# A decoder layer on eight cores: an attention projection split and reordered, and three diagonals of a selective scan moved to GpSimd

### What is the reference?

```python
# x: (4, 256, 256)
def L0_attn(x):                      # 16 heads of 16, on layernorm(x)
    scores = einsum('bhsd,bhtd->bhst', q, k) / sqrt(16)
    attn = einsum('bhst,bhtd->bhsd', softmax(scores), v)
    return einsum('bse,fe->bsf', attn, Wo)

def L1_attn(resid):                  # 512 channels, 16 states
    x = rmsnorm(resid) * norm_w
    skip = x @ W_skip.T
    x = silu(causal_conv4(x @ W_in.T) + conv_b)
    A = -exp(A_log)
    delta = softplus(x @ W_d1.T @ W_d2.T + b_d2)
    Bt, Ct = x @ W_Bm.T, x @ W_Cm.T
    # for each time t:
    h = exp(delta_t[:, :, None] * A) * h + (delta_t * x_t)[:, :, None] * Bt_t[:, None, :]
    y_t = einsum('ben,bn->be', h, Ct_t)
    y = (y + x * W_D) * silu(skip)
    return resid + y @ W_out.T
```

### Which lines change?

In the attention the second key projection's two halves are issued on the two sides of the first turned maxima, after the scores of heads 4 and 5, and two filler products are dropped. The second group's first transposed scores go ahead of the first group's values. On ScalarE the second group's first two exponentials and the addition of ones to the low keys come behind the copy of the values, and the first copies of gate and up weights move into the loop's first turn. In the scan stage the first z is converted first and the second behind the first low part; diagonals 1 to 3 of B are all made on GpSimd, ahead of the second product, once the first low part is there (before: diagonal 1 on VectorE, 2 and 3 on GpSimd around the second product). The second product is turned one unit later, the subtraction of its high part is issued behind the sums, the first unit's scans wait for one decay each, and the second delta is finished behind the first unit's scans.

```diff
--- before.py
+++ after.py
@@ -466,12 +466,11 @@
             scores(2, 3)
             second_projection(2, "wq1", 0)
             second_projection(2, "wq1", 1)
-            second_projection(3, "wk1", 0)
-            second_projection(3, "wk1", 1)
             scores(4)
             scores(5)
+            second_projection(3, "wk1", 0)
             turn_max(0)
-            nm.warm(eng, PJ, 2)
+            second_projection(3, "wk1", 1)
             scoresT(0, 0)
             scores(6)
             project_v(0)
@@ -485,9 +484,11 @@
                     scores(GH * g + 4)
                     scores(GH * g + 5)
                 if g == 1:
+                    scoresT(g, 0)
                     eng.wait_ge(v_sb, 1)
-                values(g - 1, (1, 1, 3)[g - 1])
-                scoresT(g, 0)
+                values(g - 1, (0, 1, 3)[g - 1])
+                if g > 1:
+                    scoresT(g, 0)
                 if g + 1 < G:
                     scores(GH * g + 6)
                     scores(GH * g + 7)
@@ -662,26 +663,30 @@
             high(3)
             exps(0, 0)
             exps(0, 1)
-            low_with_one(3)
             exps(0, 2)
             exps(0, 3)
             eng.wait_ge(v_ones, 1)
             eng.wait_ge(v_ps, TT)
             eng.activation(V1[:, :, :, 0:HD], M[:, :].rearrange("p (h n c) -> p h n c", h=TT, c=HD),
                            ACT.Copy).then_inc(v_sb, 1)
-            gate_high(0)
+            exps(1, 0)
+            exps(1, 1)
+            low_with_one(3)
             def keep_heads(k):
                 eng.wait_ge(xo_ps, k + 1)
                 eng.activation(xoT[:, k, :], PJ[:, k * S:(k + 1) * S], ACT.Copy).then_inc(xo_sb, 1)
 
             for g in range(1, G):
                 keep_outT(g - 1)
-                exps(g, 0)
-                exps(g, 1)
+                if g > 1:
+                    exps(g, 0)
+                    exps(g, 1)
                 if g == G - 1:
                     keep_heads(0)
                 exps(g, 2)
                 exps(g, 3)
+                if g == 1:
+                    gate_high(0)
                 if g < 2 * KD - 1:
                     gate_high(g)
             gate_high(2 * KD - 1)
@@ -1153,7 +1158,7 @@
     with ExitStack() as ctx:
         sb, ps = tiles_of(ctx, nc)
         UNITS, NB, LAG, ND = KE * NQ, 6, 3, 3
-        TURN_AT, HIGH_AFTER, LESS_AT, LOW_AFTER = {2: 1, 5: 2, 9: 3}, {2: 1, 6: 2, 10: 3}, {3: 1, 6: 2, 10: 3}, {3: 1, 7: 2, 11: 3}
+        TURN_AT, HIGH_AFTER, LESS_AT, LOW_AFTER = {3: 1, 5: 2, 9: 3}, {2: 1, 6: 2, 10: 3}, {3: 1, 6: 2, 10: 3}, {3: 1, 7: 2, 11: 3}
         DX_AFTER = {1: 2, 5: 3}
         LAST_Q = (NQ - 1) * NN
         LOGS_AFTER = {2: 2, 4: 3}
@@ -1267,12 +1272,11 @@
 
                 eng.wait_ge(cin_r, e + 2 if e else 1)
                 eng.tensor_scalar(cin[:, e, OWN, 0:KC - 1], cin[:, e, 0, P:], small.carry, None, ALU.mult).then_inc(pad_r, 1)
-            eng.wait_ge(bt_r, 1)
-            eng.wait_ge(diag_dve, 2)
-            diagonal(eng, 2).then_inc(diag_pool, 1)
+            eng.wait_ge(low_r, 1)
+            for q in (1, 2, 3):
+                diagonal(eng, q).then_inc(diag_pool, 1)
             eng.wait_ge(dl_r, 2)
             product(eng, 1).then_inc(dx_pool, 1)
-            diagonal(eng, 3).then_inc(diag_pool, 1)
             eng.wait_ge(c_in, 16)
             for k in range(UNITS - 1):
                 q = k % NQ
@@ -1359,13 +1363,16 @@
                 if k >= 2:
                     eng.wait_ge(h_r, k - 1)
                 if k == 0:
+                    eng.wait_ge(z_r, 1)
+                if k == 1:
+                    eng.wait_ge(z_act, 1)
+                if k == 0:
+                    eng.wait_ge(diag_dve, 1)
+                elif k < NQ:
+                    eng.wait_ge(diag_pool, k)
+                if k == 2:
                     eng.wait_ge(z_r, 2)
-                if k == 1:
                     eng.wait_ge(z_act, 2)
-                if k < 2:
-                    eng.wait_ge(diag_dve, k + 1)
-                elif k < NQ:
-                    eng.wait_ge(diag_pool, k - 1)
                 for a in range(2):
                     if q == 0:
                         eng.wait_ge((high_r, low_r)[a], e + 1)
@@ -1419,23 +1426,23 @@
             mm.then_inc(bt_ps, 1)
             z(2)
             z(3)
-            nm.warm(eng, SPARE, 4)
+            nm.warm(eng, SPARE, 3)
             turn(0)
             eng.wait_ge(w["m_out"][1], 16)
-            nm.warm(eng, SPARE, 5)
+            nm.warm(eng, SPARE, 2)
             finished = [NQ * e + 2 * NQ for e in range(KE - 1)]
             turned_after = (13, 14, 16)
             for k in range(UNITS + LAG):
                 if k < UNITS:
                     inputs(k)
-                if k in LESS_AT:
-                    less_high(LESS_AT[k])
                 if k < LAG:
                     nm.warm(eng, TR, (0, 3, 3)[k])
                 if k in TURN_AT:
                     turn(TURN_AT[k])
                 if k >= LAG:
                     sums(k - LAG)
+                if k in LESS_AT:
+                    less_high(LESS_AT[k])
                 if k in finished:
                     output(finished.index(k))
                 if k in turned_after:
@@ -1488,16 +1495,14 @@
 
             def logs(e):
 
-                if e == 0:
-                    eng.wait_ge(d2_ps, 1)
-                elif e == 1:
-                    eng.wait_ge(z_r, 1)
+                if e < 2:
+                    eng.wait_ge(d2_ps, e + 1)
                 else:
                     eng.wait_ge(z_act, 2)
                 if e >= 2:
                     eng.wait_ge(dl_r, e - 1)
                 tile = az[:, e % 2, :]
-                if e == 0:
+                if e < 2:
                     eng.activation(tile, Z[e], ACT.Abs, bias=small.b_d2[:, e:e + 1]).then_inc(az_r, 1)
                 else:
                     eng.activation(tile, delta[:, e, :], ACT.Abs).then_inc(az_r, 1)
@@ -1518,7 +1523,7 @@
                 e, q = k // NQ, k % NQ
                 at = e * NS + q * NN + n
                 op = eng.activation(dec[:, k % ND, n, :], delta[:, e, :], ACT.Exp, scale=A[:, at:at + 1])
-                if n == NN - 1:
+                if k == 0 or n == NN - 1:
                     op.then_inc(dec_r, 1)
 
             def decays(k, states=range(NN)):
@@ -1599,8 +1604,7 @@
 
             def keep_z(e):
                 eng.wait_ge(d2_ps, e + 1)
-                if e == 0:
-                    eng.wait_ge(az_r, 1)
+                eng.wait_ge(az_r, e + 1)
                 eng.tensor_scalar(delta[:, e, :], Z[e], small.b_d2[:, e:e + 1], None, ALU.add).then_inc(z_r, 1)
 
             def low(e):
@@ -1608,7 +1612,6 @@
                 eng.tensor_tensor(dxT[:, e, :, 1, :], TR[:, :].rearrange("p (k e) -> p k e", k=NBLK),
                                   dxT[:, e, :, 0, :].bitcast(F32), ALU.subtract).then_inc(low_r, 1)
 
-            keep_z(1)
             keep_z(0)
             eng.wait_ge(bt_ps, 1)
             eng.tensor_scalar(bT[:, :], TR[:, 0:NBLK * NS], 1.0, None, ALU.mult).then_inc(bh_r, 1)
@@ -1616,6 +1619,7 @@
             eng.tensor_tensor(bT[TB:P, :], TR[TB:P, 0:NBLK * NS], bT[TB:P, :].bitcast(F32), ALU.subtract).then_inc(bt_r, 1)
             def with_log(e):
 
+                eng.wait_ge(z_r, e + 1)
                 eng.wait_ge(lz_r, e + 1)
                 eng.scalar_tensor_tensor(delta[:, e, :], delta[:, e, :], 0.0, az[:, e, :], ALU.max, ALU.add).then_inc(dl_r, 1)
 
@@ -1626,25 +1630,29 @@
             eng.wait_ge(bt_r, 1)
             diagonal(eng, 0).then_inc(diag_dve, 1)
             low(0)
-            diagonal(eng, 1).then_inc(diag_dve, 1)
-            with_log(1)
+            keep_z(1)
 
             def gated(e):
                 eng.wait_ge(y_r, NQ * e + NQ)
                 eng.tensor_tensor(yT[:, e, :], Y[e % 2][:, 0:P], gate[:, e, :], ALU.mult).then_inc(yT_r, 1)
 
             for k in range(UNITS):
-                eng.wait_ge(dec_r, k + 1)
+                if k:
+                    eng.wait_ge(dec_r, NN + k)
                 eng.wait_ge(u_r, k + 1)
                 if k >= NB:
                     eng.wait_ge(y_r, k - NB + 1)
                 ins = U[k % 2][:, :].rearrange("p (t n) -> p n t", n=NN)
                 for n in range(NN):
+                    if k == 0:
+                        eng.wait_ge(dec_r, n + 1)
                     op = eng.tensor_tensor_scan(hb[k % NB][:, n, :], dec[:, k % ND, n, :], ins[:, n, :], 0.0, ALU.mult, ALU.add)
                     if k == UNITS - 1:
                         op.then_inc(scanned, 1)
                 if k < UNITS - 1:
                     op.then_inc(h_r, 1)
+                if k == 0:
+                    with_log(1)
                 if k % NQ == 2 and k >= NQ + 2:
                     gated(k // NQ - 1)
 
```

### What did one profiled run look like?

One profiled execution on the slowest core, in us unless ns is written; L12 is line 12 of the kernel. 1 busy time (PEld: TensorE's weight loads), 2 busy tenths in 40 slices (PEclk: granted clock), 3 DMA queues, 4 the chain that ended last, 5 costly groups with the idle time before them and its releaser, 6 DMA issues.

```text
span 191.8 us, 3692 instructions; the slowest of 8 cores (191.2 to 191.8 us)
## 1 busy us (share of the span) xinstructions
PE 175.7 (92%) x1315; PEld 154.8 (81%) x1315; DVE 151.2 (79%) x348; ACT 118.8 (62%) x257; POOL 65.4 (34%) x73
## 2 busy tenths in 40 slices
PE   7799999977879899999999799899999899999994
PEld 7588666557878799968846788899999698999993
DVE  1768579276868867987897999999999777999932
ACT  2464787993647635550478889997860069867330
POOL 4370356582210200003110299899996110000000
PEclk9999999999999999999999999999999999999999
DMA  5999999994000000000000500000444992000000
GB/s 149 245 322 331 330 319 333 341 334 182 2 0 3 0 0 0 3 0 0 2 0 5 181 38 2 3 2 0 100 149 125 309 289 102 0 3 0 0 0 27
DMA packets 5089, 20.31 MB, mean 106 GB/s; under 512 B 960, under 2 KB 1616, under 8 KB 3408
## 3 DMA queue, kind: packets, MB, share of 16 engines
q1 hardware_dynamic: 5072, 20.08, 33.0%
HBM read 19.94 MB, written 0.14 MB: 105 GB/s over the span
## 4 chain that ended last, share of the span: by engine, by line
PE 57%; DVE 23%; ACT 9%; issue 5%; POOL 3%; DMA 2%; DVEq 0%; POOLq 0%; ACTq 0%
PE m_y L1388 6%; PE m_u L1373 5%; ACT m_decay L1520 3%; DVE m_conv L1592 3%; PE a_m L438 2%; PE a_scoresT L426 2%; PE e_out L1759 2%; DVE s_won L1069 2%; DMA X<-in_x 2%; PE e_turned L1800 2%; PE e_out L1761 2%; PE e_out L1760 2%; PE s_gate_up L1016 2%; PE e_gate L1760 2%; PE e_gate L1761 2%
## 5 line engine op out<-in xcount | busy, mean ns | idle before, releaser
L1643 DVE TENSOR_TENSOR_SCAN m_h<-m_decay,m_u 128x256 f32<-128x256 f32 x64 | 37.7, 662 | 0.8 <-ACT m_decay L1520 0.5
L1520 ACT ACTIVATE m_decay<-m_deltaT,m_A 128x256 f32<-128x256 f32 x64 | 26.9, 498 | 1.5 <-DVE m_h L1643 1.4
L221 DVE TENSOR_TENSOR experts_low<-experts,experts_high 128x768 fp32r<-128x768 f32 (+1 forms) x26 | 22.7, 900 | 0.0
L214 ACT ACTIVATE experts_high<-experts 128x768 fp32r<-128x768 f32 (+1 forms) x30 | 22.0, 795 | 0.0
L1373 PE MATMUL m_u<-m_b_diag,m_dxT 128*128 128x256 f32 x128 | 19.7, 296 | 1.5 <-ACT m_deltaT L1547 0.8
L1281 POOL TENSOR_TENSOR m_h<-m_h,m_C 128x512 f32<-128x512 f32 x15 | 19.0, 1285 | 2.5 <-DVE m_h L1643 2.5
L1373 PEld LDWEIGHTS m_u<-m_b_diag,m_dxT 128*128 128x128 f32 x128 | 16.5, 190 | 2.4 <-ACT m_deltaT L1547 1.1
L1388 PE MATMUL m_y<-m_h,identity 128*128 128x128 f32 x128 | 16.5, 275 | 0.0
L1388 PEld LDWEIGHTS m_y<-m_h,identity 128*128 128x128 f32 x128 | 15.6, 192 | 0.1
L1907 DVE SCALAR_TENSOR_TENSOR e_act<-e_up,e_share,e_silu 128x96 f32<-128x96 f32 (+2 forms) x34 | 8.9, 318 | 4.1 <-ACT e_silu L1844 2.3
L622 ACT ACTIVATE a_probsT<-a_scoresT 128x512 f32<-128x512 f32 x16 | 8.7, 595 | 3.4 <-PE a_scoresT L426 3.3
(11 more groups left out here) (392 smaller groups left out, 501.8 us busy)
## 6 DMA issues: line engine op xcount, KB each, us to landing
experts<-in_experts SPq DMA_DIRECT2D x9, 1152.0 KB, 15.4
f_gate<-in_f_gate SPq DMA_DIRECT2D x1, 1024.0 KB, 10.2
f_up<-in_f_up SPq DMA_DIRECT2D x1, 1024.0 KB, 12.8
f_down<-in_f_down SPq DMA_DIRECT2D x1, 1024.0 KB, 14.8
m_C<-c_scratch SPq DMA_DIRECT2D x1, 1024.0 KB, 5.8
wq<-in_wq SPq DMA_DIRECT2D x2, 256.0 KB, 4.6
wk<-in_wk SPq DMA_DIRECT2D x2, 256.0 KB, 5.1
m_in<-in_m_in SPq DMA_DIRECT2D x1, 512.0 KB, 15.1
```

The source lines that it names most:

```text
L214: eng.activation(high[:, at], whole[:, at], ACT.Copy).then_inc(self.high_r, 1)
L221: eng.tensor_tensor(low[:, at], whole[:, at], high[:, at].bitcast(F32), ALU.subtract).then_inc({"dve": self.low_dve_r, "pool": self.low_po ...
L1520: op = eng.activation(dec[:, k % ND, n, :], delta[:, e, :], ACT.Exp, scale=A[:, at:at + 1])
L1643: op = eng.tensor_tensor_scan(hb[k % NB][:, n, :], dec[:, k % ND, n, :], ins[:, n, :], 0.0, ALU.mult, ALU.add)
```

### What were the times without the change?

| what | value |
| --- | --- |
| time, median of 3 runs (lowest to highest) | 194.14 us (193.66 to 194.2) |
| the profiled execution: its time, its span | 193.61 us, 191.8 us |
| spans of the 8 cores, granted TensorE clock | 191.2 to 191.8 us, 0.998 to 1.000 |
| busy: TensorE, VectorE, ScalarE, GpSimd | 92%, 79%, 62%, 34% |
| the 64 scans on VectorE (line 1643) | 37.7 us busy, 0.8 us idle before them |
| the 64 decays on ScalarE (line 1520) | 26.9 us busy, 1.5 us idle before them |

### What was expected?

The prediction took two in-order engines to set the pace, VectorE's scans waiting for ScalarE's decays in the scan stage and ScalarE's loop in the attention: 194.14 + 1.3 + 0.4, about 195.8 us, range 194.8 to 196.6.

### Did it help?

New time over old: 1.0118, so slower.

| | before | after |
| --- | --- | --- |
| time, median (lowest to highest) | 194.0 us (193.66 to 194.2) | 196.2 us (195.62 to 196.56) |
| ratio to before | 1 | 1.0118, 95% interval 1.0105 to 1.0131 |
| profiled execution: time, span of the slowest core | 193.61 us, 191.8 us | 196.35 us, 194.6 us |

What follows compares the result with a forecast made beforehand.

Steps and rivals of the forecast that it cites:

- The first scan starts 0.9 us earlier: Scan stage, VectorE: the first scan starts near 108.3 us, not 109.22, the second diagonal no longer standing ahead of it.
- The fourth unit 1.3 us later: Scan stage: the fourth unit's scans begin at 118.0 us instead of 116.72, behind ScalarE's copy of the turned product; +1.3 us.
- ended the product 7.1 us behind the low part: GpSimd, scan stage: low part ends at 107.5, then three diagonals (5.8) and the second product (1.3), ending at 114.6 us.
- its copy starts 1.2 us behind the product's end: TensorE turns the second product in 1.1 us, so ScalarE's copy of it starts at 115.8 us instead of 114.49.
- its 2.2 us: ScalarE, scan stage: the fourth unit's decays end 2.2 us behind the start of the turned product's copy, giving 118.0 us.
- the 1.3 forecast: Whole scan stage: +1.3 us, since whatever moves the fourth unit moves everything behind it.
- The attention costs 0.4 us through ScalarE's copies: Attention: work from ScalarE's early gaps returns in its loop, ahead of exponentials and the first output copy; +0.4 us left over.
- The turned maxima did come 0.6 us earlier: Attention: the turned maxima and the first turned scores come about 0.6 us earlier.
- the second pair of gate and up copies: ScalarE's attention loop: these copies, 0.63 us each, stand ahead of the third group's exponentials, which waited only 0.25 us.
- The sum: Whole kernel: 194.14 + 1.3 (scan stage) + 0.4 (attention), about 195.8 us; slower given a chance of 0.84.

### Why was the prediction right, and where its steps missed?

The prediction was 195.8 us, slower by 1.7; measured were 196.2 us, slower by 2.2.

**The main cause.** In the scan stage ScalarE's copy of the second block's turned product stands in its queue ahead of the fourth unit's decays. Of the three diagonals only the first changed engines; the second and third were made on GpSimd before, too. But the change put all three (5.80 us) ahead of that product and turned the product one unit later: counted from VectorE's copy of d1, which opens the stage, the product ended at 13.17 us instead of 10.76, and VectorE then stood 2.11 us in front of the fourth unit, 0.47 before. With the scan part of the change alone the kernel took 195.42 us against 194.0, 1.4 of the 2.2 us. With the product back ahead of the third diagonal, turned one unit earlier, and the subtraction of its high part back ahead of the sums, the last scan ended 46.43 us behind the copy of d1 at the full clock (47.93 with the change, 46.47 before), although all three diagonals stayed on GpSimd and the second delta stayed between the units. At the full clock, then, moving the first diagonal was not the loss, the order behind it was. In time, with three filler products in the attention in both kernels, these orders took the ratio to the kernel before from 1.0081 (1.0065 to 1.0097) to 1.0032 (1.0019 to 1.0046). The product's place and its turn were put back together, and no run parts them; by the trace of the changed kernel the late turn would have held the copy nearly as long by itself, as TensorE came to it only 0.45 us behind the product's end.

**The first scan starts 0.9 us earlier: right, 0.80 us.** It bought nothing: VectorE now finishes the second delta between the first two units, and the second unit began 10.10 us behind the copy of d1, 10.01 before. A gain at the head of a chain counts only as far as the next operation or wait that takes it back.

**The fourth unit 1.3 us later: short, 1.75 us.** The prediction ended the product 7.1 us behind the low part, and it ended 7.12 us behind. The missed step was to let the turn follow the product at once, so that its copy starts 1.2 us behind the product's end; it started 1.54 us behind. TensorE turned it behind the fourth unit's inputs, which waited 0.71 us for the second unit's scans, and those ended late because the second delta ahead of them took 0.95 us; the prediction had no such term between the first units. From the copy to the fourth unit's scans its 2.2 us held (2.21). The units behind gave back about 0.3 us, so the stage lost 1.46 us against the 1.3 forecast.

**The second delta is stretched by GpSimd's work.** It is a VectorE operation on two operands in SBUF, and with the change it took 0.95 to 0.96 us on every core, all of it beside a diagonal on GpSimd. The first block's delta, with GpSimd idle, took 0.42 to 0.43 us, and so did the second delta in the kernel before, where GpSimd's first diagonal began only 0.23 us behind its start, at 109.11 us on core 3, and left it unstretched:

```profile
108.88 0.42 DVE L1620 SCALAR_TENSOR_TENSOR m_deltaT<-m_deltaT,m_abs_z 128x256 f32<-128x256 f32 x1
```

Four scans beside GpSimd's diagonals, with one operand in PSUM, kept their 2.42 us. A second operation points the same way: VectorE's subtraction for 128x768 expert weights, with two operands in SBUF, took 0.94 to 0.99 us in all other places of both kernels, and 1.24 to 1.25 us where GpSimd made the next such subtraction beside it, as here on core 0 with the change:

```profile
38.38 1.25 DVE L221 TENSOR_TENSOR experts_low<-experts,experts_high 128x768 fp32r<-128x768 f32 x1
...
38.88 2.43 POOL L221 TENSOR_TENSOR experts_low<-experts,experts_high 128x768 fp32r<-128x768 f32 x1
```

The Trainium skill, SBUF — State Buffer, section "Who interferes with whom", says that a VectorE instruction with two SBUF inputs contends with a GpSimd instruction that reads SBUF, and one with at most one does not, outside the two-port modes; the 0.95 and 1.24 us of these operations and the unchanged scans agree with it. No run here gave the delta another operand or another time to prove it.

**The attention costs 0.4 us through ScalarE's copies: the wrong reason.** The turned maxima did come 0.6 us earlier, as forecast, and the second pair of gate and up copies did delay the second output copy by 0.6 us, but only 0.23 us of this reached the third group's exponentials and 0.13 us the attention's end: 28.59 against 28.46 us at the full clock. What the prediction left out is TensorE's clock.

With the addition of ones (0.81 us on ScalarE) ahead of the first output copy, TensorE waited 0.71 us for that copy, and behind this the granted clock fell from 2.4 to 1.2 GHz on four of eight cores; those took 29.6 to 29.85 us. No run moved that addition alone. The change also drops three filler products in the attention, one of them shortly ahead of this wait, but in the 2 us in front of the stretch with the wait TensorE was busy for 1.86 us, 1.90 before. Three filler products in the wait kept the full clock there and gave back 0.67 us (195.53 instead of 196.2). Over the profiled executions with the new attention the clock fell there on 10 of 32 cores without the fillers and on none of 16 with them; with the old attention it fell on none of 16. The Trainium skill, TensorE: Matmul & The Clock Gate, Part 1, says that the gate has these two states and follows how busy the array has been. The traces agree on the two levels, and in the attention the clock fell only where the wait stood open. But the 2 us with the wait were busy for 1.29 to 1.38 us on the cores that lost the clock and for 1.28 to 1.32 us on those that kept it: why one core keeps its clock and the next does not, no run here tells.

**The sum.** At the full clock the scan stage's 1.46 us and the attention's 0.13 us, less 0.15 us behind the scan, make 1.44 us; the kernel with the fillers in the attention's wait measured 1.53 us over the one before. The remaining 0.67 us is the clock in the attention, on the cores that then set the time. That the total came out near the forecast is in part luck: the clock's share stood where ScalarE's copies had been counted, 0.67 us that the prediction had no term for, beside 0.13 us instead of 0.4 for the copies. With the two orders of the scan and the fillers put in, the kernel took 194.31 us against 193.71, 0.32% over before (0.19 to 0.46%), and 193.98 to 194.11 us in the executions in which no core's mean clock was under 0.998. Of these 0.3 to 0.4 us 0.13 are the attention's; the rest was not traced. So the rest of the change gains nothing that can be measured.

**What stays open.** In the scan the clock fell too, on one core in the changed kernel and on three of eight with the two orders put back, behind TensorE's wait of 1.34 us for the diagonal that was moved to GpSimd. It cost 0.4 us in the first case and 1.2 us in the second, where the decays no longer covered it. Over the profiled executions it fell there on 7 of 48 cores with the new scan stage and on none of 16 with the old one. So the move itself may have a price through the clock (the change also drops four filler products ahead of the scan, so the wait is not its only candidate), and part of the 194.31 us with fillers and both orders, where it fell on no core of the profiled execution, may be chance. No filler was tried in that wait.

### What carries over to other kernels?

Before moving work to an idle engine, list what else that engine's queue feeds, and which in-order queue stands behind each of these: here a product that went behind one more diagonal, and was turned one unit later, held another engine's decays, through a copy. When one hold is taken away, look for the next one that it hid. And a short wait on TensorE has a price of its own when the clock falls behind it: compare the granted clock of every core by stage, not only the mean, before putting such a loss down to a queue.

### What was not expected of the hardware?

The same program with the same waits lost the clock on some cores and not on others in one execution, at 1.0 to 1.3 us each, and the slowest core sets the time. A VectorE operation with two SBUF operands took 0.95 us beside GpSimd's diagonals instead of 0.42, another 1.24 us instead of 0.95. GpSimd's diagonals took 1.90 to 1.95 us each before and 5.80 us for three after, beside VectorE's scans, against 1.22 us for one on VectorE.
